# Second attention: the score products of four heads issued together instead of in two pairs

## The diff under test

In `cross_tensor`, the products of all four heads are issued in the first half of a step; none are issued in the second half. `score_products` runs its two terms in the outer loop and the heads in the inner one, waits before the first term of each head for the exponential of that head in the step before, and raises `scores_ready` once, behind its last product, by half the number of heads. VectorE waits for `scores_ready` of the first pair before head 0 and of the second pair before head 2.

```diff
     for s in range(PV_LAG if ended else UNITS):
         late = None if ended and s >= T_LAG else behind(g, s, T_LAG)
         for pair in range(2):
-            if not ended:
-                score_products(pe, A, Q, g, s, PAIRS[pair])
+            if not ended and pair == 0:
+                score_products(pe, A, Q, g, s, range(H4))
             at = behind(g, s, PV_LAG) if pair == 0 else None
             if at:
                 go, u = at
```

## The computation

```python
scores = jnp.einsum('bqhd,bkhd->bhqk', q, k) / np.sqrt(HD).astype(np.float32)
mask = jnp.tril(jnp.ones((l, l), dtype=bool))
scores = jnp.where(mask, scores, jnp.float32(-1e+30))
p = jax.nn.softmax(scores, axis=-1)
o = jnp.einsum('bhqk,bkhd->bqhd', p, v)
```

## Baseline

| what | value |
|---|---|
| median of three runs | 1655.64 us |
| profiled execution | 1659.02 us, span 1656.3 us |
| TensorE matmul busy | 1460.7 us (88%) |
| VectorE busy | 1026.2 us (62%) |
| ScalarE busy | 669.9 us (40%) |
| GpSimd busy | 361.2 us (22%) |
| score products of the second attention, first and last start | 703.4 and 830.3 us |
| in 703 to 837 us: VectorE's extrema waited for TensorE's scores | 25.9 us in 34 waits |
| in 703 to 837 us: ScalarE's exponentials waited for VectorE's extrema | 35.4 us in 33 waits |
| in 703 to 837 us: TensorE's turns (weight loads) waited for ScalarE's exponentials | 13.9 us in 25 waits |

### One profiled run, no edit

One profiled execution on the slowest core, in us unless ns is written; L12 is line 12 of the kernel. 1 busy time (PEld: TensorE's weight loads), 2 busy tenths in 40 slices (PEclk: granted clock), 3 DMA queues, 4 the chain that ended last, 5 costly groups with the idle time before them and its releaser, 6 DMA issues. The chain is left out here.

```text
span 1656.3 us, 26012 instructions
## 1 busy us (share of the span) xinstructions
PE 1460.7 (88%) x8930; PEld 1112.7 (67%) x8930; DVE 1026.2 (62%) x2271; ACT 669.9 (40%) x1608; POOL 361.2 (22%) x494
## 2 busy tenths in 40 slices
PE   6999999999986999488877978729999999999984
PEld 4777777777755877355545656517787777777773
DVE  4465555555565455378867576466666676666657
ACT  4554555555442222266646546333212222222212
POOL 2454554555342222033310011000000000000004
PEclk9999999999967999689988989759999999999997
DMA  4110120110044543070002110042122221212207
GB/s 178 39 52 14 65 67 22 44 65 27 2 140 134 159 120 96 29 292 2 2 3 50 26 51 6 21 152 77 55 74 76 76 75 53 75 55 72 63 3 202
DMA packets 54156, 116.48 MB, mean 70 GB/s; under 512 B 7174, under 2 KB 29720, under 8 KB 53272
## 3 DMA queue, kind: packets, MB, share of 16 engines
q1 hardware_dynamic: 52312, 106.60, 19.2%
q0 software_dynamic: 1728, 8.39, 2.6%
HBM read 86.66 MB, written 24.12 MB: 67 GB/s over the span
## 5 line engine op out<-in xcount | busy, mean ns | idle before, releaser
L1979 PE MATMUL ffn_GU<-x2h,ffn_hi 128*128 128x512 f32 x704 | 278.7, 396 | 3.7 <-issue 3.7
L1979 PE MATMUL ffn_GU<-x2l,ffn_hi 128*128 128x512 f32 x704 | 276.2, 392 | 0.0
L357 POOL TENSOR_TENSOR sa_probs<-sa_probs,sa_inverse 128x128 f32<-128x128 f32 (+3 forms) x256 | 176.8, 720 | 216.5 <-DVE sa_inverse L309 215.7
L757 PE MATMUL sa_projected<-xh,wh 128*128 128x512 f32 x384 | 161.3, 420 | 17.0 <-DVE xl L871 12.1
L2088 ACT ACTIVATE ffn_gate<-ffn_GU,ffn_scales 128x512 f32<-128x512 f32 x44 | 30.4, 690 | 347.7 <-PE ffn_GU L1979 347.7
L240 ACT ACTIVATE sa_probs<-sa_S,sa_shift 128x128 f32<-128x128 f32 (+3 forms) x256 | 132.0, 525 | 67.0 <-DVE sa_shift L250 66.5
L1979 PEld LDWEIGHTS ffn_GU<-x2h,ffn_hi 128*128 128x128 f32 x704 | 133.2, 189 | 32.2 <-issue 3.9
L1995 PE MATMUL Y<-ffn_hi,ffn_hh 128*128 128x512 f32 x352 | 143.4, 407 | 12.2 <-DVE ffn_raw L2209 4.6
L757 PE MATMUL sa_projected<-xh,wl 128*128 128x512 f32 x384 | 153.9, 401 | 0.0
L757 PE MATMUL sa_projected<-xl,wh 128*128 128x512 f32 x384 | 153.6, 400 | 0.0
L1979 PEld LDWEIGHTS ffn_GU<-x2l,ffn_hi 128*128 128x128 f32 x704 | 133.2, 189 | 27.6
(11 more groups left out here) (268 smaller groups left out, 2892.1 us busy)
## 6 DMA issues: line engine op xcount, KB each, us to landing
ffn_raw<-in_ffn SPq DMA_DIRECT2D x66, 512.0 KB, 3.7
raw_weights<-in_wqkv SPq DMA_DIRECT2D x24, 512.5 KB, 4.4
raw_weights<-in_wo SPq DMA_DIRECT2D x8, 512.0 KB, 5.8
scratch_x<-raw_weights SPq DMA_DIRECT2D x8, 512.0 KB, 3.3
x_pair<-scratch_x SPq DMA_DIRECT2D x4, 1024.0 KB
x_pair<-x_then_sums POOLq DMA_DIRECT2D x4, 1024.0 KB, 7.1
scratch_x<-x_then_sums SPq DMA_DIRECT2D x4, 1024.0 KB, 4.0
x_then_sums<-scratch_x POOLq DMA_DIRECT2D x8, 512.0 KB, 6.9
```

The lines of the kernel that those rows point to most:

```text
L357: last = pool.tensor_tensor(p, p, A.inverse[:, u % RING, j:j + 1].broadcast_to((P, n)), ALU.mult)
L757: last = pe.matmul(bank[:, :], w[:, m, c, :], x[:, c, at], start=(k == 0), stop=(k == len(terms) - 1), skip_group_check=True)
L1979: last = pe.matmul(bank, w[s][m][:, c * P:(c + 1) * P], x[:, c, at], start=(n == 0), stop=(n == len(terms) - 1))
```

## Measured

Run time stayed within half a per cent, up by 0.37%.

The changed kernel takes 1660.17 us (median of 19 runs, 1654.11 to 1662.72) against 1654.40 us for the kernel before on the same chip (19 runs). The ratio is 1.0037, with a 95% interval of 1.0026 to 1.0047: 4.3 to 7.8 us slower, outside the range that was forecast, on its faster side.

The account below looks back on a forecast made before the run. The prediction took a closed loop through each step of the second attention as the bound, 4.7 to 5.0 us against 4.0 us. Over 32 steps it added 28 us, all in this stage, giving 1684 us, range 1668 to 1698 us.

Parts of the forecast that it names:

- The direction and the loop: Second attention: slower by over 0.5%, chance 0.88; first extremum waits for the fourth exponential, closing a loop through each step.
- The size of the loop: Second attention: 3.58 us of VectorE and ScalarE links plus products and hand-overs, 4.7 to 5.0 us against 4.0 us.
- the forecast loss: Second attention: the longer loop adds 22 to 32 us over 32 steps, taken as 28 us.
- the products and the hand-overs between engines: Loop's end: products' start to extremum 0.8 to 1.0 us, mean over sizes; hand-overs between engines 0.3 to 0.4 us.
- The gain that was granted: Second pair's scores no longer stand behind turns and value products; at most 0.7 us a step could come back.
- the way to the other side: Loop fits under VectorE's 3.3 us of work; about 0.3 us a step back, about 1646 us; faster: chance 0.05.

## Afterwards

### Why the prediction was wrong in size and right in mechanism

**The main cause.** The kernel became slower, by 5.8 us, because a step's first extremum (VectorE's row extremum of the first head's scores) waits for TensorE's score products of all four heads, and the last of these wait for ScalarE's fourth exponential of the step before: there is one scores tile, and one signal for four heads. That makes a closed loop through every step, and the loop, 17.07 us for a round of four steps (128, 256, 384 and 512 keys), is longer than the 16.08 us that the kernel before needed for them. With the products left ahead of the turns (TensorE's transposes of the probabilities) but issued and signalled pair by pair, so that the first pair is free of that exponential, the kernel took 1654.34 us against 1654.67 us before, and the stage fell from 143.68 us to 137.10 us (134.94 us before).

**The direction and the loop: right.** The prediction named the chain two extrema, two lifts (VectorE's copies of the turned probabilities to SBUF), third extremum, two exponentials, products, next first extremum. In the timeline after, these links follow one another with no other wait between them. With the wait for the fourth exponential added alone to the kernel before, it took 1710.89 us, 3.5% more.

**The size of the loop: the step that failed.** The prediction added the loop up from mean durations and estimates and put it at 4.7 to 5.0 us a step against 4.0 us; 28 us for 32 steps is 4.88 us a step. It measured 17.07 / 4 = 4.27 us. Because the gain or loss is the small difference of two such numbers, 0.6 us too much in the loop made the forecast loss three times that of the stage, and nearly five times that of the kernel. The links, read from the starts in the timeline after, in us (first extremum of the four steps at 749.04, 754.21, 757.95, 761.53 and the next at 766.11):

| link | 512 keys | 128 | 256 | 384 | mean | forecast |
|---|---|---|---|---|---|---|
| two extrema, to the lifts | 1.27 | 0.54 | 0.73 | 1.00 | 0.89 | 1.04 |
| two lifts, to the third extremum | 0.93 | 1.21 | 0.40 | 0.67 | 0.80 | 0.97 |
| third extremum, to the third exponential | 0.84 | 0.44 | 0.58 | 0.70 | 0.64 | 0.52 and a hand-over |
| two exponentials, to the last read-out | 1.45 | 0.80 | 1.02 | 1.24 | 1.13 | 1.05 |
| products, to the next first extremum | 0.68 | 0.75 | 0.85 | 0.97 | 0.81 | 0.8 to 1.0 and hand-overs |
| sum | 5.17 | 3.74 | 3.58 | 4.58 | 4.27 | 4.7 to 5.0 |

Two terms were mis-sized. First, the forecast added mean durations, but instructions that follow one another on VectorE overlap at their ends: two extrema of 512 keys last 0.70 and 0.73 us and occupy 1.27 us, two lifts of 384 columns are done in 0.93 us by the next start, where the kernel before shows 0.551 us as the mean of one. That is about 0.32 us of the 0.6 us. Second, the products and the hand-overs between engines were put at 1.1 to 1.4 us in all and measured 0.94 us. From the start of the fourth head's first product to the next extremum it is 0.63, 0.69, 0.80 and 0.92 us by size, a mean of 0.76 us; the forecast had 0.93 us at 512 keys from the trace before, which held, and took 0.8 to 1.0 us as the mean over the sizes, though a pair's products took only 0.63, 0.70 and 0.81 us at the other sizes in the kernel before. The hand-overs were 0.05 us from the read-out to the product and about 0.13 us in the third extremum's link (0.64 us less the 0.51 us of an extremum), 0.18 us instead of 0.3 to 0.4 us. Together that is 0.36 us less than the 1.30 us in the 4.88 us. The exponentials were 0.08 us longer than forecast.

From the fourth head's first product on, the burst for four heads is thus no longer than that for a pair, because the products of different heads overlap: in the 128-key step the four second-term products took 0.43 us together, where one first-term product lasts 0.32 us. The Trainium skill states a rule that bears on this, in "TensorE: Matmul & The Clock Gate", section "The mechanism": a weight load overlaps with matmuls in flight only where the row groups of the array differ. The trace agrees: the weight loads of the four took 0.29 us from 753.58, beside the product that runs from 753.58 to 753.90.

**The gain that was granted: not seen in the time.** The prediction let at most 0.7 us a step come back from the second pair's earlier products, and named as the way to the other side a loop that fits under VectorE's own work. It doesn't fit: VectorE idles 0.49 to 1.31 us before every first extremum of the round in the table. With the first pair free of the wait, so that the loop is open, the kernel took 1654.34 us against 1654.67 us, and a mean round 16.27 us: no gain. One round of that profile, the only one at full clock, took 15.06 us, 1.0 us less than before; whether the move gains that much where the clock holds was not tested.

**From stage to kernel.** The stage lost 8.74 us in the profile, the kernel 5.8 us in the medians (4.3 to 7.8 us). The next stage gave back 1.98 us: its first eight products took 2.79 us after, at a granted clock of 1.00, and 4.49 us before, at 0.61. That is one profile each, and the other 1 us lies within the interval.

**The clock: no cause here.** TensorE's granted clock falls to 0.50 from 749 to 752 us of the timeline, behind the waits for exponentials; the first of these stretches (us, busy and count of TensorE, its weight loads, VectorE, ScalarE, GpSimd, granted clock, DMA share, GB/s):

```profile
749.00:750.00 1.00, 1.00 (x6) 1.00 (x5) 0.96 (x3) 0.35 (x2) 0.56 (x2) 0.50 0.00 0
```

With ten idle turns, whose output nothing reads, at the head of each 512-key step the clock stayed at 1.00, and a round still took 17.05 to 17.16 us, the kernel 1661.64 us. One end stays open: 2 of the 19 runs of the changed kernel, with 0.936 and 0.937 over the whole program, took 1655.6 and 1654.1 us, and no profile shows which stage was shorter in them.

### What to carry to other kernels

When work is moved ahead of an in-order engine's other work, ask which wait moves with it and which signal now stands behind that wait: issuing and signalling the early half by itself kept the price away here (1654.34 us against 1660.17 us). When a new loop is to be compared with an old pace, add the distances from start to start, not mean durations, and read every link at each size, not at the largest alone; an error of 0.6 us in 4.3 us turned 8 us into 28 us. A link taken out of one loop should be followed to the loop that it enters: with the first two lifts put behind the extrema the kernel took 1663.75 us, no less than the changed kernel's 1660.17 us.

### What the runs showed of the hardware

TensorE's granted clock took two levels in the rounds of this stage, 1.00 (2.4 GHz) and 0.50 (1.2 GHz). In the changed kernel it was 0.50 for about 3 us of a 17 us round, after the waits before a 512-key step, and ten idle turns put into those waits kept it at 1.00. The Trainium skill, "TensorE: Matmul & The Clock Gate", section "What's actually happening", states that there are only two states and none between. The trace agrees: the three whole microseconds from 749 to 752 us show 0.50, and values between, as 0.82 from 752 to 753 us, stand only where the level changes.

Whether that dip costs time depended on what set the pace. In the closed loop it cost nothing (17.07 us at 0.90, 17.05 us at 1.00). With the loop open one round at 1.00 took 15.06 us and the others, at 0.89 to 0.90, took 16.02 to 16.78 us; that the clock made this difference was not tested.

Instructions that follow one another on VectorE overlap at their ends: two extrema of 0.70 and 0.73 us occupied 1.27 us from the first start to the next instruction's.
